# Spectral layers kept feature-major in a rotated basis, with the residual sums made by an identity matmul

### Which function is being tuned?

```python
...
        def _to_quaternion(x):
            p1 = jnp.diff(x, axis=1, prepend=x[:, :1])
            p2 = jnp.roll(x, 1, axis=2)
            p3 = jnp.cos(x)
            return jnp.stack([x, p1, p2, p3], axis=-1)
...
        def _attention(x, aw, ab, pw, pb):
            B, S, _ = x.shape
            qkv = (x @ aw + ab).reshape(B, S, H, 3 * HD)
            q, k, v = jnp.split(qkv, 3, axis=-1)
            qk = _hamilton(_to_quaternion(q), _to_quaternion(k))
            qkv_p = _hamilton(qk, _to_quaternion(v))
            f = jnp.fft.fftn(qkv_p.astype(jnp.complex64), axes=(-3, -2))
            out = jnp.fft.ifftn(f * _spectral_filter(S), axes=(-3, -2)).real
            a = out[..., 0] * (1.0 + 0.1 * _modulation(S))
            return a.reshape(B, S, E) @ pw + pb

        def _layer(x, p):
            ln1w, ln1b, aw, ab, pw, pb, ln2w, ln2b, fw, fb, mw, mb = p
            x = x + _attention(_layernorm(x, ln1w, ln1b), aw, ab, pw, pb)
            h = _layernorm(x, ln2w, ln2b)
            h = jax.nn.gelu(h @ fw + fb, approximate=False) @ mw + mb
            return x + h
        for i in range(L):
            x = _layer(x, (ln1_w[i], ...))
        return x
...
    x = x + _L1_attn_ref(_layernorm(x, axis=-1), ...)
```

### Which lines change?

The stream of the layers becomes `xs`, feature-major and multiplied by an orthogonal symmetric matrix U, the Hartley matrix over the root of 128. In that basis the mean of a position is its first component alone. A norm is then: the square by ScalarE (`sq`), four one-column matmuls with `ev` (which skips the first component) for the variance, ScalarE's copy with the epsilon, GpSimd's root, four matmuls that spread the root over the partitions, and one VectorE multiply of `xs` (`scale`). The norms' weights and biases and U are folded into each layer's weights on the chip (`prepare`), for layers 1 to 3 during the first three half-steps.

The residual sum is an accumulation in bank 0: `stream` multiplies `xs` by the identity, `out` or `mproj` adds the projection, and ScalarE reads the bank twice, squared and plain, with the bias column. At the end the stream is turned back (`give_back`).

The cosine's argument is made in turns, without ScalarE's absolute value. The last Hamilton instruction is split in two, and the Hartley matmuls with it. The order of the instructions within a half-step is new, the layers and the loads in the stage before are unrolled, all layers' weights stay in SBUF, and their loads go between those of the experts. `keep_warm` is called for three matmuls in a half-step, from the fourth on.

```diff
...
-                with sp.Fori(1, ME // 2) as i:
+                for i in range(1, ME // 2):
                     for j in range(2):
                         sp.wait_ge(gu, (i * 2 + j - 1) * MU)
                         load_expert(sp, S, A, i * 2 + j, j)
+                    load_layer(sp, S, A, i)
...
+                def biases(l):
+                    dve.wait_ge(b_in, l + 1)
+                    dve.tensor_tensor(bcol[:, l], psum[:, 6, 0:LRAW - LQB], cols[:, l, LQB:LRAW], ALU.add).then_inc(b_out, 1)
+                    dve.wait_ge(b_out, l + 1)
+                    dve.tensor_scalar(ucol[:, l], bcol[:, l, 0:NQ], 1.0 / TURN, 0.25, ALU.mult, ALU.add).then_inc(ub_out, 1)
+
+                def scale(h, i, bank):
+                    dve.wait_ge(bc_in[h], i + 1)
+                    dve.wait_ge(x_new[h], i + 1)
+                    dve.tensor_tensor(xn[:, h], psum[:, bank], xs[:, h], ALU.mult).then_inc(xn_out[h], 1)
...
+                def reduce(h, l, j):
+                    u = Q[:, h, 3, KQV[j]]
+                    dve.wait_ge(y_out[h], 3 * l + j + 1)
+                    dve.scalar_tensor_tensor(out=u, in0=Y[:, j], scalar=ROUND, in1=u, op0=ALU.subtract, op1=ALU.subtract
+                                             ).then_inc(red[h], 1)
...
+                def give_back(h):
+                    t = slice(HB * h, HB * h + HB)
+                    dve.wait_ge(t_in[h], 1)
+                    dve.tensor_tensor(xres[:, t], psum[:, 1 + h].rearrange("p (b d) -> p b d", b=HB), xres[:, t], ALU.add
+                                      ).then_inc(last[h], 1)
...
                         differ(h, l, 0)
-                        reduce(h, l, 0)
                     if o is not None:
                         filtered(o, m)
-                        residual(o, m, 7, p_in, x1)
-                        statistics(o)
+                        reduce(h, l, 0)
+                    if h is None:
+                        scale(o, 2 * m + 1, 7)
+                        give_back(o)
+                        return
+                    differ(h, l, 1)
+                    dve.wait_ge(roll_out[h], 3 * l + 1)
+                    dve.wait_ge(cosd[h], 3 * l + 1)
+                    dve.wait_ge(dif[h], 3 * l + 2)
+                    dve.tensor_tensor(r, bc(0, four), b, ALU.mult).then_inc(ham, 1)
+                    reduce(h, l, 1)
+                    dve.tensor_tensor(sq_view(t[0]), bc(1, two), sq_view(b)[:, :, ::-1], ALU.mult).then_inc(ham, 1)
                     if o is not None:
-                        normalise(o, m, 1)
-                    if h is None:
-                        residual(o, m, 0, y_in, x2)
-                        return
-                    reduce(h, l, 1)
-                    differ(h, l, 1)
+                        scale(o, 2 * m + 1, 7)
+                    dve.wait_ge(roll_out[h], 3 * l + 2)
+                    dve.tensor_tensor(sq_view(t[1]), bc(2, two), sq_view(b)[:, ::-1], ALU.mult).then_inc(ham, 1)
                     reduce(h, l, 2)
...
+                    dve.wait_ge(ham, base + 2)
+                    dve.tensor_tensor(r[:, 0:4:2], r[:, 0:4:2], t[0][:, 0:4:2], ALU.subtract).then_inc(ham, 1)
+                    dve.tensor_tensor(r[:, 1:4:2], r[:, 1:4:2], t[0][:, 1:4:2], ALU.add).then_inc(ham, 1)
+                    dve.wait_ge(cosd[h], 3 * l + 2)
+                    dve.tensor_tensor(t[2], bc(3, four), b[:, ::-1], ALU.mult).then_inc(ham, 1)
                     differ(h, l, 2)
...
+                    dve.wait_ge(ham, base + 5)
+                    dve.tensor_tensor(r[:, 0:4:3], r[:, 0:4:3], t[1][:, 0:4:3], ALU.subtract).then_inc(ham, 1)
+                    dve.tensor_tensor(r[:, 1:3], r[:, 1:3], t[1][:, 1:3], ALU.add).then_inc(ham, 1)
+                    if o is not None and m == LL - 1:
+                        give_back(o)
+                    dve.wait_ge(ham, base + 8)
+                    dve.tensor_tensor(r[:, 0:2], r[:, 0:2], t[2][:, 0:2], ALU.subtract).then_inc(ham, 1)
+                    dve.tensor_tensor(r[:, 2:4], r[:, 2:4], t[2][:, 2:4], ALU.add).then_inc(ham, 1)
+                    dve.wait_ge(x_out[h], 3 * l + 3)
+                    dve.wait_ge(dif[h], 3 * l + 3)
+                    dve.wait_ge(roll_out[h], 3 * l + 3)
+                    dve.wait_ge(cosd[h], 3 * l + 3)
+                    dve.wait_ge(ham, base + 9)
+                    dve.tensor_tensor(r[:, 0:2], r[:, 0:2], v[:, 0:2], ALU.mult).then_inc(ham, 1)
+                    if o is not None and m < LL - 1:
+                        scale(o, 2 * m + 2, 5)
+                    dve.wait_ge(ham, base + 10)
+                    dve.tensor_tensor(r[:, 2:4], r[:, 2:4], v[:, 2:4], ALU.mult).then_inc(ham, 1)
+                    if 2 * l + h < LL - 1:
+                        biases(2 * l + h + 1)
...
+                act.wait_ge(S.in_l, 64)
+                act.activation(U[:], hart[:], ACT.Copy, scale=float(D) ** -0.5).then_inc(u_made, 1)
+                act.activation(UE[:], hart[:], ACT.Copy, scale=float(D) ** -0.5).then_inc(ue_made, 1)
...
+                def prepare(l):
+                    act.wait_ge(p_in, 5 * l + 1)
+                    act.activation(wcT[:], psum[:, 4, 0:P], ACT.Copy).then_inc(p_out, 1)
+                    act.wait_ge(p_in, 5 * l + 2)
+                    act.activation(wqkv[:, l, 0:HALF], psum[:, 5], ACT.Copy).then_inc(p_out, 1)
...
+                def residual(h, l, i):
+                    if i == 0:
+                        act.wait_ge(o_in[h], l + 1)
+                    else:
+                        act.wait_ge(m_in[h], l + 1)
+                    col = bcol[:, l, LPB - LQB + i:LPB - LQB + i + 1]
+                    if i == 0 or l < LL - 1:
+                        act.activation(sq[:, h], psum[:, 0], ACT.Square, bias=col).then_inc(sq_out[h], 1)
+                    act.activation(xs[:, h], psum[:, 0], ACT.Identity, bias=col).then_inc(x_new[h], 1)
+
+                def variance(h, i, bank):
+                    act.wait_ge(v_in[h], i + 1)
+                    act.activation(var[:, h], psum[:, bank, 0:HB], ACT.Identity, bias=eps[:]).then_inc(v_out[h], 1)
...
+                def turns(h, l, j, n):
+                    cc = 2 * j
+                    act.wait_ge(q_in[h], NQ * l + n + 1)
+                    act.activation(Q[:, h, 3, KQV[j]], psum[:, 1 + n % 3], ACT.Identity, scale=1.0 / TURN,
+                                   bias=ucol[:, l, cc:cc + 1]).then_inc(u_out[h], 1)
+                    act.wait_ge(u_out[h], 3 * l + j + 1)
+                    act.activation(Y[:, j], Q[:, h, 3, KQV[j]], ACT.Identity, bias=rnd[:]).then_inc(y_out[h], 1)
...
+                def cosine(h, l, j):
+                    y = Q[:, h, 3, KQV[j]]
+                    act.wait_ge(red[h], 3 * l + j + 1)
+                    act.activation(y, y, ACT.Sin, scale=-TURN).then_inc(cosd[h], 1)
...
+                        if h == 0 and l == 0:
+                            act.wait_ge(ub_out, 1)
...
+                        plain(h, l, 0, 0)
+                        turns(h, l, 0, 0)
+                        plain(h, l, 1, 1)
+                        rolled(h, l, 0, 2)
                         cosine(h, l, 0)
+                        turns(h, l, 1, 1)
                     if o is not None:
-                        take_norm(o, m, 1)
+                        residual(o, m, 0)
+                    if h is not None:
+                        rolled(h, l, 1, 3)
+                    if o is not None:
+                        variance(o, 2 * m + 1, 7)
                     if h is not None:
                         cosine(h, l, 1)
+                        plain(h, l, 2, 4)
+                        turns(h, l, 2, 4)
+                        rolled(h, l, 2, 5)
+                        cosine(h, l, 2)
                     if o is not None:
                         gelu(o, m)
+                    if h is not None and 2 * l + h < LL - 1:
+                        scaled_u(2 * l + h + 1)
+                        prepare(2 * l + h + 1)
+                    if o is not None:
+                        residual(o, m, 1)
+                    if o is not None and m < LL - 1:
+                        variance(o, 2 * m + 2, 5)
...
+                def prepare(l):
+                    pe.wait_ge(S.in_w[l], 48)
...
+                    for n in range(NQ):
...
+                    pe.matmul(psum[:, 4, 0:P], wp[:, l], hart[:], start=True, stop=True).then_inc(p_in, 1)
+                    pe.wait_ge(du_made, 2 * l + 2)
+                    pe.matmul(psum[:, 5], dU[:, 0], wqkv[:, l, 0:HALF], start=True, stop=True).then_inc(p_in, 1)
+                    pe.wait_ge(p_out, 5 * l + 1)
+                    pe.matmul(psum[:, 4, 0:NQ * P - HALF], dU[:, 0], wqkv[:, l, HALF:NQ * P], start=True, stop=True)
...
+                def variance(h, i, bank):
+                    pe.wait_ge(sq_out[h], i + 1)
                     for k in range(HB):
-                        m = pe.transpose(psum[:, 0, k * P:(k + 1) * P], xhat[:, HB * h + k], ident[:])
```

(189 more changed lines are left out.)

252 lines of the change are left out of this document (87 added, 165 removed).

### What did one profiled run look like?

One profiled execution on the slowest core, in us unless ns is written; L12 is line 12 of the kernel. 1 busy time (PEld: TensorE's weight loads), 2 busy tenths in 40 slices (PEclk: granted clock), 3 DMA queues, 4 the chain that ended last, 5 costly groups with the idle time before them and its releaser, 6 DMA issues. The chain is left out here.

```text
span 813.1 us, 8962 instructions
## 1 busy us (share of the span) xinstructions
PE 623.4 (77%) x2737; PEld 380.1 (47%) x2737; DVE 505.6 (62%) x1029; ACT 311.5 (38%) x494; POOL 126.5 (16%) x147
## 2 busy tenths in 40 slices
PE   4996888967489998999944678787878777767445
PEld 3444676735356685466631343434434333334224
DVE  2665566456776633544468695877869695925655
ACT  2333443424164431322216346373626354413330
POOL 1012211021453201000020111111111212101101
PEclk9999999979899985999967899999999999969557
DMA  8000000000200004100020000000000000000000
GB/s 271 2 0 1 1 0 0 1 0 1 78 1 0 0 1 130 27 27 26 1 56 0 20 1 0 14 20 0 13 0 19 0 13 0 1 0 0 1 0 26
DMA packets 10985, 15.27 MB, mean 19 GB/s; under 512 B 2769, under 2 KB 7761, under 8 KB 10705
## 3 DMA queue, kind: packets, MB, share of 16 engines
q1 hardware_dynamic: 10960, 14.97, 6.0%
HBM read 14.44 MB, written 0.52 MB: 18 GB/s over the span
## 5 line engine op out<-in xcount | busy, mean ns | idle before, releaser
L62 PE MATMUL psum<-ctxT,ident 128*128 128x512 f32 x142 | 76.7, 672 | 2.5 <-PEq L1930 2.5
L1278 POOL TENSOR_TENSOR rstd<-mv,eps 128x4 f32<-128x4 f32 x17 | 23.3, 1372 | 261.9 <-DVE mv L1305 261.9
L1257 DVE TENSOR_TENSOR l_r<-l_r,l_t 128x1024 f32<-128x1024 f32 x48 | 56.3, 1212 | 0.0
L1480 PE MATMUL psum<-l_xnT,l_wqkv 128*128 128x512 f32 x96 | 50.6, 655 | 7.0 <-ACT l_xnT L1405 7.0
L1473 PE MATMUL psum<-ident,xhat 128*128 128x128 f32 x64 | 14.1, 359 | 53.0 <-DVE xhat L1313 53.0
L1257 DVE TENSOR_TENSOR l_t<-l_q 128x2048 f32<-128x2048 f32 x24 | 54.1, 2282 | 0.0
L1410 ACT ACTIVATE l_q<-psum,l_col_a 128x512 f32<-128x512 f32 x48 | 32.4, 677 | 40.2 <-PE psum L1480 40.2
L1035 DVE TENSOR_TENSOR m_fT<-m_sg,psum 128x512 f32<-128x512 f32 x32 | 21.9, 687 | 31.9 <-ACT m_sg L1001 31.9
L1001 ACT ACTIVATE m_sg<-psum 128x512 f32<-128x512 f32 x32 | 19.0, 597 | 58.5 <-PE psum L1099 58.4
L62 PEld LDWEIGHTS psum<-ctxT,ident 128*128 128x128 f32 x142 | 28.2, 215 | 27.0 <-issue 27.0
L1473 PEld LDWEIGHTS psum<-ident,xhat 128*128 128x128 f32 x64 | 9.2, 179 | 64.8 <-DVE xhat L1313 62.0
(11 more groups left out here) (261 smaller groups left out, 1354.0 us busy)
## 6 DMA issues: line engine op xcount, KB each, us to landing
l_wqkv<-in_lwqkv_dram SPq DMA_DIRECT2D x4, 384.0 KB, 3.2
m_wg<-in_mwg_dram SPq DMA_DIRECT2D x8, 128.0 KB, 2.3
m_wu<-in_mwu_dram SPq DMA_DIRECT2D x8, 128.0 KB, 2.5
m_wd<-in_mwd_dram SPq DMA_DIRECT2D x1, 1024.0 KB, 6.1
l_wf<-in_lwf_dram SPq DMA_DIRECT2D x4, 256.0 KB, 2.4
l_wm<-in_lwm_dram SPq DMA_DIRECT2D x1, 1024.0 KB, 7.6
xres<-in_x_dram SPq DMA_DIRECT2D x1, 512.0 KB, 3.4
p_wkT<-in_pwkT_dram SPq DMA_DIRECT2D x1, 512.0 KB, 4.0
```

The lines of the kernel that those rows point to most:

```text
L62: pe.matmul(S.psum[:, bank], S.ident[:], S.ctxT[:, 0:HALF], start=True, stop=True)
L1257: eng.tensor_tensor(out, x, y, op).then_inc(done, 1)
L1278: pool.tensor_tensor(S.rstd[:, h], S.mv[:, h, :, 1], S.eps[:, 0:HB], ALU.add).then_inc(N[h].eps, 1)
L1480: pe.matmul(psum[:, 1 + k % 3], wqkv[:, k], xnT[:, h], start=True, stop=True).then_inc(q_in[h], 1)
```

### How fast was the old version?

| | |
|---|---|
| median of 3 runs | 817.95 us |
| the profiled execution's own time | 815.12 us |
| its span in the trace | 813.1 us |
| PE busy | 623.4 us (77%) |
| PEld busy | 380.1 us (47%) |
| DVE busy | 505.6 us (62%) |
| ACT busy | 311.5 us (38%) |
| POOL busy | 126.5 us (16%) |
| mean granted TensorE clock | 0.899 of full speed |

### Did it help?

Change in run time: +0.4%.

The changed kernel takes 820.45 us (median of 8 runs, 819.15 to 823.95) against 817.58 us before: a ratio of 1.004, with a 95% interval of 1.0026 to 1.0054. It is slower, by about 3 us. The profiled executions span 818.2 us after and 813.1 us before.

A forecast was written before the change was run, and what follows sets the result against it. The prediction took VectorE to bound the kernel where the change acts. Seven half-steps save 7 x 7.5 = 52 us, folding costs 11 us, a net gain of 41 us: 777 us, range 752 to 800 us.

The forecast's parts named there:

- VectorE's work: In each half-step, sums, statistics and normalisations of 5.3 us leave VectorE and two multiplies of 1.4 us come in: 4 us less.
- The half-step: VectorE's waits of 5.9 us lose 4.5 and regain about 1, so a half-step falls from 37.5 to some 30 us.
- the way to a slower kernel: Each norm's seven handoffs bring its scaling 8 us late in every half-step: about 830 us; chance of slower 0.05.
- The folding: Folding holds up ScalarE and TensorE: 4 us in each of two early half-steps, 3 us before the first projections, 11 us.
- The sum: Over the whole program, seven half-steps save 52 us and folding costs 11 us: a net gain of 41 us.
- The clock: Fewer filler matmuls may lower TensorE's clock; with ScalarE's Sin table load this gives back about 1 us a half-step.

### Why was the prediction wrong?

The main cause of the measured outcome is that two new costs ate the work that VectorE lost. Folding the weights on the chip costs 29 to 30 us: with no folding at all the kernel took 791.29 us, 0.9674 of before, where the change took 1.004 of it. By the traces 27 us of this lie in the spectral layers, from their first statistics to the last filter multiply. And the new norm is a chain of handoffs that keeps VectorE's waits where they were, 9.7 us a half-step against 9.1: with the chain left out of the half-steps (and layer 0's weights folded once for all) the kernel took 757.4 us in one run and a half-step 28.5 us; with the chain it took 799.11 us and a half-step 33.6.

- **VectorE's work: right.** The prediction took 4 us a half-step off VectorE, 5.3 us of sums, statistics and normalisations less 1.4 us for two multiplies. Its busy time in a half-step fell from 28.3 to 23.9 us.
- **The half-step: the step that failed.** The prediction let the waits shrink by 3.5 us net "because the norm is ready before the last Hamilton half", and came to 30 us. Measured, an undisturbed half-step takes 33.65 us: the norm is not ready. The wait for the first projection's copy went down from 2.47 to 1.47 us and the one for the output projection went away, but VectorE then waited 3.03 and 2.40 us for the spread root, and 2.17 us for a cosine behind its table load; in all 9.7 us, against 9.1 before. The saving was 37.5 - 33.65 = 3.9 us a half-step or 27 us over seven, not 52. The half-step of 28.5 us without the chain lies below the 30 us forecast, so it was this step that failed and not the count of work. That a late norm takes the gain back was the way to a slower kernel that the prediction had priced; it came at 5.4 us of waits a half-step, where 8 had been put. Which link of the chain makes it late stays open. By the rows of the wait of 3.03 us, the root ahead of it took 1.65 us longer than the next norm's (2.66 against 1.01) and the spreading 0.9 us longer than at the higher clock (2.08 against 1.16); that these two are most of the wait is an estimate that no run tested.
- **The folding: right in kind, wrong in size.** The prediction gave it 11 us: 4 us in each of two half-steps and 3 at the start. Folding only layer 0 made the kernel 20 us faster (0.9791 of before) and the two half-steps 9.4 and 7.2 us shorter; dropping that too made it another 8 to 10 us faster, and the start, from the first statistics to the first filter multiply, 6.6 us shorter. In each of four places the folding is 7 to 13 us of matmuls and copies that wait for one another. In the two half-steps they stand in the queues of TensorE and ScalarE ahead of the residual, so the norm and VectorE wait for all of it; at the start they stand ahead of the transposes of the first norm. In the first half-step, where no residual stands behind it, the folding cost nothing: the stretch from the first statistics to the first filter multiply took 52.7 us with it and 52.8 without it.
- **The sum.** The forecast was -41 us. The half-steps fell short by 7 x 3.65 = 26 us and the folding cost some 18 us more than priced; -41 + 26 + 18 is 3, and the kernels differ by 2.9 us. That it closes so well is luck in part. The sixth and seventh half-step took 35.5 and 37.8 us and not 33.65, so the seventh gained nothing (37.4 before). And the 29 to 30 us put down to the folding hold 2.4 us of the last stage and 1.3 us ahead of the spectral layers, in code that dropping the folding didn't touch.
- **The clock: not shown to be a cause.** The prediction gave TensorE's clock a part of 1 us. The mean granted clock did fall, from 0.95 of full speed in a half-step before to 0.85 in an undisturbed one after. With only layer 0 folded and two more fillers in a half-step it was 0.95 again, but the half-step took 34.4 us, and the kernel 0.9753 of before against 0.9791 without these fillers, with overlapping intervals. What the half-step would take at the higher clock throughout, no run shows.
- **The identity matmuls.** The second half of the change bought nothing: with the sums put back on VectorE the kernel took 812.37 us, 8 us less than with them on TensorE (2.4 us of it in the untouched last stage), and with the folding out of the way the two ways were alike (798.12 and 799.11 us). VectorE adds while it would wait: its wait for the cosine fell from 2.17 to 1.11 us.

### What carries over to other kernels?

When work is taken off the busiest engine, count its waits in one stage before and ask of each whether what ends it also comes earlier; here 4.4 us of work went and the waits stayed at 9 to 10 us, because statistics that VectorE had made itself became a chain through ScalarE, TensorE and GpSimd that it waits for. Work that is done once, such as folding weights, is not small because it is rare: what stands behind it in an engine's queue waits for all of it (here a square whose input was there at 486.9 us started at 495.0), so it belongs where no critical instruction follows, or outside the program. No run here tried such a place.

### What did the runs show of the hardware that was not expected?

**GpSimd's root takes 1.01 us or up to 2.94 us, by what VectorE does.** The timeline of GpSimd in the kernel after:

```profile
609.66 1.01 POOL L1239 TENSOR_TENSOR l_rs<-l_var,nhalf 128x4 f32<-128x4 f32 x1 [16.67 <-ACT l_var L1402]
623.95 2.66 POOL L1239 TENSOR_TENSOR l_rs<-l_var,nhalf 128x4 f32<-128x4 f32 x1 [13.28 <-ACT l_var L1402]
```

At 609.66 VectorE is idle; at 623.95 it is in a multiply with two inputs in SBUF that ends at 625.74, and the root ends 0.87 us behind that. The Trainium skill, "SBUF — State Buffer", section on who interferes with whom, says that the two engines share a pair of SBUF ports as an exclusive lock, against a VectorE instruction with two SBUF inputs too. The trace agrees: 2.66 us beside one, 1.01 us without. The kernel with the sums on VectorE bears it out: its roots start at other points of the multiply, and those caught beside one of 2.28 us take 1.97 to 2.94 us, but each ends 0.85 to 0.88 us behind the multiply.

**An unchanged stage took 2.2 us longer.** Busy times and granted clock (the third figure from the right) of the last stage, first in the kernel after, then in the kernel before:

```profile
795.00:818.00 23.00, 15.26 (x62) 11.91 (x62) 11.26 (x49) 1.34 (x3) 2.40 (x4) 0.57 0.07 24
```

```profile
792.00:813.00 21.00, 11.39 (x62) 8.33 (x62) 11.35 (x49) 1.45 (x3) 2.40 (x4) 0.74 0.07 25
```

The same 62 matmul records are busy for 15.26 us at a mean clock of 0.57 and 11.39 us at 0.74. From its first statistics to the end the stage took 22.2 us (796.00 to 818.2) against 20.0 (793.14 to 813.1). In the traces of the six kernels of the experiments, one execution each, it took 19.8 us, at a mean clock of 0.76. With the sums on VectorE that is 2.4 of the 8 us by which that kernel was faster. So a change can cost or gain some 2 us in code that it doesn't touch; what set the clock there, no run shows.
